# Attention stage of a fused attention and mixture-of-experts kernel: softmax scaling moved to the PSUM eviction, heads summed in PSUM

**Trace summary.** One profiled execution on the slowest core, in us unless ns is written; L12 is line 12 of the kernel. 1 busy time (PEld: TensorE's weight loads), 2 busy tenths in 40 slices (PEclk: granted clock), 3 DMA queues, 4 the chain that ended last, 5 costly groups with the idle time before them and its releaser, 6 DMA issues. The chain is left out here.

```text
span 913.1 us, 16982 instructions
## 1 busy us (share of the span) xinstructions
PE 704.9 (77%) x5122; PEld 638.7 (70%) x5122; DVE 713.8 (78%) x1460; ACT 418.1 (46%) x736; POOL 454.7 (50%) x378
## 2 busy tenths in 40 slices
PE   2701279999999999999999998688999999980000
PEld 2600268988989889898898987587999999970000
DVE  6999768999999998999989998564656556554655
ACT  2820156666656666566665666332433433420000
POOL 1445566777777777777777776100000000007775
PEclk9755599999999999999999999798999999995555
DMA  9990100000000000000000000387898888963443
GB/s 307 378 340 28 69 24 18 19 22 18 19 17 17 20 17 21 17 17 18 17 22 17 17 17 17 104 258 237 265 274 260 266 271 266 271 198 109 122 122 108
DMA packets 87627, 105.58 MB, mean 116 GB/s; under 512 B 8369, under 2 KB 83122, under 8 KB 87218
## 3 DMA queue, kind: packets, MB, share of 16 engines
q1 hardware_dynamic: 61922, 71.06, 24.9%
q0 software_dynamic: 6144, 16.79, 5.9%
q10 hardware_dynamic: 19536, 17.44, 5.6%
HBM read 61.22 MB, written 44.04 MB: 115 GB/s over the span
## 5 line engine op out<-in xcount | busy, mean ns | idle before, releaser
L856 ACT ACTIVATE w_f<-ps_s 128x1024 f32<-128x1024 f32 x64 | 65.7, 1026 | 157.8 <-PE ps_s L731 157.8
L1017 POOL TENSOR_TENSOR pair_lo<-pair_f,pair_hi 128x512 fp32r<-128x512 f32 x64 | 106.1, 1658 | 51.4 <-ACT pair_hi L883 51.4
L1314 DVE TENSOR_TENSOR he<-ps_gu,gate_e 64x256 f32<-64x256 f32 x128 | 54.6, 427 | 87.8 <-ACT gate_e L1263 86.9
L1377 POOL TENSOR_TENSOR pace<-minus_half 128x1 f32<-128x1 f32 x12 | 2.8, 234 | 236.9 <-DVE slot_now L1392 236.7
L938 DVE TENSOR_TENSOR w_lo<-w_f,w_hi 128x1024 fp32r<-128x1024 f32 x64 | 88.7, 1386 | 24.2 <-ACT w_hi L864 24.2
L1031 POOL TENSOR_TENSOR q_scale<-q_var,minus_half 128x4 f32<-128x4 f32 x64 | 67.8, 1060 | 46.7 <-DVE q_var L956 45.2
L1014 POOL TENSOR_TENSOR pair_f<-w_f 128x512 f32<-128x512 f32 x64 | 85.4, 1334 | 5.2 <-ACT w_f L856 2.9
L729 PE MATMUL ps_acc<-wo_hi,ot_hi 128*128 128x256 f32 x256 | 77.3, 302 | 1.8 <-DVE attn_out L987 1.8
L729 PE MATMUL ps_q<-wq_hi,xs_hi 128*128 128x256 f32 x256 | 77.6, 303 | 0.0
L731 PE MATMUL ps_q<-wq_hi,xs_lo 128*128 128x256 f32 x256 | 72.9, 285 | 0.0
L730 PE MATMUL ps_q<-wq_lo,xs_hi 128*128 128x256 f32 x256 | 72.9, 285 | 0.0
(11 more groups left out here) (215 smaller groups left out, 2270.1 us busy)
## 6 DMA issues: line engine op xcount, KB each, us to landing
we<-w_expert SPq DMA_DIRECT2D x128, 192.0 KB, 3.1
slot_x<-zeros SPq DMA_DIRECT2D x16, 1024.0 KB, 10.7
x_in<-slot_x SPq DMA_DIRECT2D x64, 256.0 KB, 3.8
slot_y<-y_out ACTq DMA_DIRECT2D x64, 256.0 KB, 3.7
x_sb<-x SPq DMA_DIRECT2D x8, 256.0 KB, 5.7
attn_out<-wq SPq DMA_DIRECT2D x1, 2048.0 KB, 12.6
wo_raw<-wout SPq DMA_DIRECT2D x1, 2048.0 KB, 18.0
x_back<-x SPq DMA_DIRECT2D x1, 2048.0 KB, 12.2
```

The costliest lines, as they stand in the source:

```text
L856: nc.scalar.activation(w_f[:, :, :], ps_s[:, :, :], ACT.Exp).then_inc(w_ready, 1)
L1017: nc.gpsimd.tensor_tensor(pair_lo[:, :], pair_f[:, :], pair_hi[:, :].bitcast(F32), ALU.subtract).then_inc(pair_lo_ready, 1)
```

**Timings so far.**

| | before |
|---|---|
| median of 3 runs | 918.1 us (914.34 to 920.6) |
| the profiled execution, its own time | 914.96 us |
| its span | 913.1 us |
| PE, PEld busy | 704.9 us (77%), 638.7 us (70%) |
| DVE (VectorE) busy | 713.8 us (78%) |
| ACT (ScalarE) busy | 418.1 us (46%) |
| POOL (GpSimd) busy | 454.7 us (50%) |
| granted TensorE clock, mean | 0.897 |

**Computes.**

```python
xn = layernorm(x)
s = attn(xn)            # below
g = silu(ffn(xn))       # top 4 of 64 experts, and two shared experts
out = x + s * g

def attn(x):            # 16 heads of 128, one k and one v shared by all heads
    xn = layernorm(x) * g_norm
    q, (k, v) = xn @ Wq, split(xn @ Wkv)
    q, k = l2norm(q * 16) * 4, l2norm(k) * 4
    attn = softmax(q @ k.T)
    return layernorm((attn @ v per head, side by side) @ Wout) * g_out
```

**Modification.** The softmax sums of a unit are taken ahead of its attention product, and their reciprocals are made on 4 rows of 128 instead of on 128 partitions of 4 columns. Four DMAs spread each row over the 128 partitions, and VectorE multiplies the attention product by them as it leaves PSUM (`ot_f`). ScalarE and VectorE split `ot_f` in SBUF. The output projections of all 16 heads of a sequence are accumulated in PSUM, and ScalarE copies the result once a sequence; the scaling and adding by VectorE and the copy and the transpose of the sums are gone. On DVE the scaled q (`q_norm`) moves from the end of a step to behind the multiplication of the next, and on ScalarE `pair_hi` moves behind `qt_hi`. The squares of q are four ScalarE instructions with an accumulated sum in place of one and a VectorE reduction. `ps_av` has two buffers, `ps_acc` one. Two thirds of the shared weights, loaded during attention before, are loaded at the start of the expert stage.

```diff
-        sh_raw = sbuf(whole, "sh_raw", [P, WS])
+        sh_first = sbuf(whole, "sh_first", [P, KC * SHC])
...
-        ps_av = psum(work_ps, "ps_av", [P, PAIR])
+        ps_av = psum(work_ps, "ps_av", [P, 2, PAIR])
-        ps_acc = psum(work_ps, "ps_acc", [P, 2, TT, D])
+        ps_acc = psum(work_ps, "ps_acc", [P, TT, D])
...
             @block.sync
...
+                        sp.wait_ge(rec_ready, u - 2)
+                        for c in range(QT):
+                            sp.dma_start(rec_b[:, i, c * P:(c + 1) * P], bcast(rec_rows[c:c + 1, i, :].unsqueeze(1), [1, P, P])).then_inc(rec_spread[i], 16)
...
             @block.tensor
...
                     if live(b, hp, 3):
 
-                        pe.wait_ge(w_lo_ready, u - 2)
-                        pe.wait_ge(w_hi_ready, u - 2)
...
-                        for j in range(TT):
-                            last = mm3(ps_av[:, :], v_hi[:, j, :], v_lo[:, j, :], w_hi[:, i, j, :], w_lo[:, i, j, :], j == 0, j == TT - 1)
-                        last.then_inc(av_done, 1)
...
                                 last = nc.tensor.matmul(sum_rows, pick_row[:, c, :], w[:, c * P:(c + 1) * P],
                                                         start=(c == 0 and w is pair_hi), stop=(c == QT - 1 and w is pair_lo))
                         last.then_inc(sums_done, 1)
+
+                        pe.wait_ge(w_lo_ready, u - 2)
+                        pe.wait_ge(w_hi_ready, u - 2)
...
+                        if live(b, hp, 5):
+                            pe.wait_ge(otf_ready, u - 4)
+                        i = (hp + 1) % 2
+                        for j in range(TT):
+                            last = mm3(ps_av[:, i, :], v_hi[:, j, :], v_lo[:, j, :], w_hi[:, i, j, :], w_lo[:, i, j, :], j == 0, j == TT - 1)
+                        last.then_inc(av_done, 1)
...
-                    if live(b, hp, 3):
-                        pe.wait_ge(sums_copied, u - 2)
-                        nc.tensor.transpose(sum_turned, w_sums[:, :], ident[:, :]).then_inc(sums_turned, 1)
...
+                        if unit == 0 and not first(b):
+                            pe.wait_ge(acc_copied, b)
                         for h in range(2):
+                            head = 2 * unit + h
                             for t in range(TT):
                                 cols = slice(h * N + t * P, h * N + (t + 1) * P)
-                                last = mm3(ps_acc[:, h, t, :], ot_hi[:, i, cols], ot_lo[:, i, cols], wo_hi[:, 2 * unit + h, :], wo_lo[:, 2 * unit + h, :], True, True)
+                                begin, end = head == 0 and t == 0, head == HEADS - 1 and t == TT - 1
+                                nc.tensor.matmul(ps_acc[:, t, :], ot_hi[:, i, cols], wo_hi[:, head, :], start=begin, stop=False, skip_group_check=True)
+                                nc.tensor.matmul(ps_acc[:, t, :], ot_hi[:, i, cols], wo_lo[:, head, :], start=False, stop=False, skip_group_check=True)
+                                last = nc.tensor.matmul(ps_acc[:, t, :], ot_lo[:, i, cols], wo_hi[:, head, :], start=False, stop=end, skip_group_check=True)
                         last.then_inc(proj_done, 1)
...
             @block.scalar
...
+                    act.wait_ge(proj_done, HP * b)
+                    nc.scalar.activation(batch_rows(b - 1, 0, TT), ps_acc[:, :, :], ACT.Copy).then_inc(acc_copied, 1)
...
+                    if live(b, hp, 4):
+                        act.wait_ge(otf_ready, u - 3)
+                        if live(b, hp, 6):
+                            act.wait_ge(proj_done, u - 5)
+                        nc.scalar.activation(ot_hi[:, hp % 2, :], ot_f[:, :], ACT.Copy).then_inc(ot_hi_ready, 1)
                     if live(b, hp, 2):
                         act.wait_ge(s_done, u - 1)
...
-                        nc.scalar.activation(ot_hi[:, (hp + 1) % 2, :], ps_av[:, :], ACT.Copy).then_inc(ot_hi_ready, 1)
...
-                        nc.scalar.activation(w_sums[0:QT, :], sum_rows, ACT.Copy).then_inc(sums_copied, 1)
...
-                        act.wait_ge(pair_ready, u - 1)
-                        nc.scalar.activation(pair_hi[:, :], pair_f[:, :], ACT.Copy).then_inc(pair_hi_ready, 1)
...
                         nc.scalar.activation(qt_hi[:, (hp + 1) % 2, :], ps_t[:, :], ACT.Copy).then_inc(qt_hi_ready, 1)
+                    if live(b, hp, 2):
+
+                        act.wait_ge(pair_ready, u - 1)
+                        if live(b, hp, 3):
+                            act.wait_ge(sums_done, u - 2)
+                        nc.scalar.activation(pair_hi[:, :], pair_f[:, :], ACT.Copy).then_inc(pair_hi_ready, 1)
...
-                        nc.scalar.activation(q_sq[:, :, :], ps_q[:, :, :, :].rearrange("p t h d -> p (t h) d"), ACT.Square).then_inc(qsq_ready, 1)
+                        for th in range(QT):
+                            last = nc.scalar.activation(q_sq[:, th, :], ps_q[:, th // 2, th % 2, :], ACT.Square, accum_out=q_sum[:, th:th + 1])
+                        last.then_inc(qsq_ready, 1)
...
             @block.vector
...
+                    if live(b, hp, 4):
+
+                        i = hp % 2
+                        dve.wait_ge(av_done, u - 3)
+                        dve.wait_ge(rec_spread[i], 16 * QT * (HP // 2 * b + hp // 2 - 1))
+                        nc.vector.tensor_tensor(ot_f[:, :], ps_av[:, i, :], rec_b[:, i, :], ALU.mult).then_inc(otf_ready, 1)
+                    if live(b, hp, 1):
+                        dve.wait_ge(qscale_ready, u)
...
+                                                bcast(q_scale[:, :].unsqueeze(2), [P, QT, DH]), ALU.mult).then_inc(qnorm_ready, 1)
+                    if live(b, hp, 4):
+                        dve.wait_ge(ot_hi_ready, u - 3)
+                        nc.vector.tensor_tensor(ot_lo[:, hp % 2, :], ot_f[:, :], ot_hi[:, hp % 2, :].bitcast(F32), ALU.subtract).then_inc(ot_lo_ready, 1)
+                    if live(b, hp, 3):
+                        dve.wait_ge(sums_done, u - 2)
+                        nc.vector.reciprocal(rec_rows[:, (hp + 1) % 2, :], sum_rows).then_inc(rec_ready, 1)
...
-                        nc.vector.tensor_reduce(q_sum[:, :], q_sq[:, :, :], AX_X, ALU.add).then_inc(q_link, 1)
...
-                        nc.vector.reciprocal(w_rec[:, (hp + 1) % 2, :], sum_cols).then_inc(rec_ready, 1)
...
-                                    nc.vector.scalar_tensor_tensor(rows, ps_acc[:, h, t, :], scale, rows, ALU.mult, ALU.add).then_inc(head_added, 1)
-                                else:
-                                    dve.wait_ge(head_added, TT * v + t + 1)
-                                    nc.vector.scalar_tensor_tensor(rows, ps_acc[:, h, t, :], scale, rows, ALU.mult, ALU.add).then_inc(unit_added, 1)
-                    if started(b):
-                        dve.wait_ge(qscale_ready, u + 1)
...
-                                                bcast(q_scale[:, :].unsqueeze(2), [P, 4, DH]), ALU.mult).then_inc(qnorm_ready, 1)
...
             @block.sync
             def _(sp):
+                for k in range(1, 3):
+                    sp.dma_start(sh_raw[k], w_shared[:, SH_PARTS[k]]).then_inc(sh_loaded[k], 16)
                 for i in range(2):
                     sp.wait_ge(rows_sent[i], 16 * SEND * B)
```

More of the change, by code:

```diff
@@ L568, in build @@
         pick_row = sbuf(work, "pick_row", [P, QT, QT], F32R)
-        q_sq = sbuf(work, "q_sq", [P, 4, DH])
+        q_sq = sbuf(work, "q_sq", [P, QT, DH])
         q_sum = sbuf(work, "q_sum", [P, 4])
@@ L584, in build @@
         pair_lo = sbuf(work, "pair_lo", [P, PAIR], F32R)
-        w_sums = sbuf(work, "w_sums", [P, P])
-        w_rec = sbuf(work, "w_rec", [P, 2, QT])
+        rec_rows = sbuf(work, "rec_rows", [QT, 2, P])
+        rec_b = sbuf(work, "rec_b", [P, 2, PAIR])
+        ot_f = sbuf(work, "ot_f", [P, PAIR])
         ot_hi = sbuf(work, "ot_hi", [P, 2, PAIR], F32R)
@@ L596, in build @@
         ps_s = psum(work_ps, "ps_s", [P, TT, PAIR])
-        ps_av = psum(work_ps, "ps_av", [P, PAIR])
+        ps_av = psum(work_ps, "ps_av", [P, 2, PAIR])
         ps_sum = psum(work_ps, "ps_sum", [P, 512])
-        ps_acc = psum(work_ps, "ps_acc", [P, 2, TT, D])
+        ps_acc = psum(work_ps, "ps_acc", [P, TT, D])
         sum_rows = ps_sum[0:QT, 0:P]
-        sum_turned = ps_sum[:, P:2 * P]
-        sum_cols = ps_sum[:, P:P + QT]
+        ps_kv = ps_av[:, 0, :].rearrange("p (t n) -> p t n", t=TT)
         pick_set = sem("pick_set")
@@ L620, in build @@
         qsq_ready = sem("qsq_ready")
-        q_link = sem("q_link")
         qsum_ready = sem("qsum_ready")
@@ L636, in build @@
         sums_done = sem("sums_done")
-        sums_copied = sem("sums_copied")
-        sums_cleared = sem("sums_cleared")
-        sums_turned = sem("sums_turned")
         rec_ready = sem("rec_ready")
+        rec_spread = [sem(f"rec_spread{i}") for i in range(2)]
+        otf_ready = sem("otf_ready")
         ot_hi_ready = sem("ot_hi_ready")
@@ L643, in build @@
         proj_done = sem("proj_done")
```

(100 more changed lines are left out.)

**Outcome.** Run time went up by 53.9%.

The kernel after takes 1412.57 us (median of 4 runs, 1408.15 to 1416.72) beside 918.5 us of the kernel before (4 runs): a ratio of 1.539, 95% interval 1.532 to 1.546. That is 494 us more.

What follows compares the result with a forecast made beforehand. TensorE was to become the bound in attention: at most 24 us of gain, 16 to 18 after expected losses, less about 4 us at the expert stage, about 13 us in sum; 905 us predicted, between 889 and 922.

Steps and rivals of the forecast that it cites:

- a unit's reciprocals pass through a DMA before VectorE can go on: Attention stage: one of four expected losses, together about half a wait a unit; the DMA had no size of its own.
- three other small losses: Attention stage: three more ScalarE instructions for squares, a hardly shorter chain to scaled q, less slack for pair sums' low part.
- its strongest way to lose: Attention stage: spreading DMAs over 5 us hold up VectorE, q comes late, a unit lengthens 0.2 us, to about 935 us.
- 13 us forecast in all: Whole kernel: the gain left by 16 to 18 us in attention and about 4 us lost at the expert stage's start.
- TensorE's waits: Attention stage: idle time at the scores' weight loads, 6.0 us over 22 units, 0.27 us each, taken as the gain.
- Half a wait a unit: Attention stage: the part of the gain expected back, half a wait a unit or so, leaving 16 to 18 us.
- its 24: Attention stage: the most to gain, TensorE's waits with the transpose of the sums, 0.37 us a unit over 64 units.
- 16 to 18: Attention stage: us of gain left after about half a wait a unit is lost again.
- 0.1 us more: VectorE in attention: the added time a unit for a longer reciprocal, about 0.1 us.
- 1.8: VectorE in attention: us less work per unit, taking it off the limit at about 5.3 us a unit.
- the shared weights ahead of the experts' first rows: Expert stage's start: 1 MB of shared weights ahead of the rows on the same queue costs about 4 us more.

**Why the forecast of 905 us was wrong.**

**The main cause.** Each of the four spreading DMAs of a unit reads one row, in one partition of SBUF (the core's on-chip memory of 128 partitions), 128 times. Such reads came out at 27 GB/s, so that the four, 256 KB in all, landed 11.5 us after the reciprocals, and VectorE, in program order, could neither multiply nor go on to the scaled q until then. A unit went from 7.1 to 14.6 us; 63 x 7.52 = 474 of the 494 us are that, and nearly all of the rest is the last two spreads of the stage, with nothing to overlap them. With as many DMAs of the same size reading 128 different rows the kernel took 918.6 us, as long as before the change; with no DMAs at all 908.4 us (both leave out the scaling by the softmax sums).

**The step that failed** is the size of one term. The forecast said that a unit's reciprocals pass through a DMA before VectorE can go on, and put this, with three other small losses, at about half of TensorE's present wait. It did name the mechanism, as its strongest way to lose: DMAs of over 5 us, VectorE held up in order, a unit 0.2 us longer, 935 us in all. They took 11.5 us and a unit grew by 7.5. Two things were missing. The first is the loop: reciprocal 0.94 us, spread 11.47 us, and 2.00 us of product, scaled q and low part until the next reciprocal. It closes on VectorE and the DMAs alone, so a unit can't be shorter than the spread plus 2.9 us. By an estimate from these figures, from 4.2 us of spread upward (7.1 - 2.9) every microsecond of it costs 64 us of the kernel, and a spread of 5 us would have cost 0.8 us a unit and not 0.2. A run in which the DMAs read rows 0 to 7 bears the loop out: a spread of 7.20 us there (409.55 to 416.75 us) goes with 10.14 us from one product to the next. The second is the rate. The forecast gave the spread, 256 KB a unit, neither a size nor a rate, and none of the rows read then showed a DMA whose reads all come from one partition: elsewhere in the kernel before the DMA engines moved up to 378 GB/s in a slice.

**Where the narrow place is.** Two runs read eight rows 16 times each in place of one row 128 times, and differ only in which eight. Rows 0 to 7 gave a flat 50 GB/s and 1127.4 us; rows 0, 4, 8, up to 28 gave bursts of up to 182 GB/s and 928.8 us. So neighbouring partitions share a way out of SBUF, and one row got the rate of one such way only, though the DMA engines were busy 50 to 90% for these 27 GB/s. The Trainium skill has a rule that bears on this, on the page SBUF — State Buffer, in Door 1: The DMA port swizzle: DMA bandwidth depends on how many of the 16 SBUF ports the partitions reach, partitions 0 to 3 lie on one port and measured 27.6 GB/s there. The traces agree: 27 GB/s from one row of these, and about 50 GB/s from rows 0 to 7, which the page puts on two ports.

**VectorE's order** makes it worse but isn't the cause. With the reciprocal moved ahead of the product, so that a spread had a step longer, the kernel took 1178.3 us and a unit 11.0 us: 234 of the 494 us come back. The slow spread keeps the rest, in a loop of two units through reciprocal, spread, scaled q and TensorE's work from that q to the sums (22.26 us).

**The clock** is a consequence. The granted TensorE clock fell from 1.00 to 0.75 in the attention stage, where TensorE, idle some 6 us of every unit before the transposes of q, spends part of its time at the lower of its two levels (1.2 and 2.4 GHz): in the turn from 603 to 617 us its matmuls of 128x256 took 0.42 us at first and 0.28 us from 605.78 us on. It costs nothing in this kernel, since TensorE is not in its loop.

**What was right.** The rest of the change did about what the forecast said of it. VectorE was the limit with TensorE close by; without the DMAs VectorE fell from 77.0 to 65.3 us of 80, TensorE stayed at 98%, and a unit went from 7.12 to 6.94 us: 63 x 0.18 = 11 us, beside 13 us forecast in all. That the two lie so close is in part luck, since terms of that sum were off. The forecast took TensorE's waits from the idle time of the weight loads ahead of the scores (6.0 us over 22 units, 0.27 us each), where the matmuls of that line had idled only 2.9 us, 0.13 us each. Half a wait a unit, which it expected to lose again, is 8.6 us and would have left 15 us of its 24, not 16 to 18. The reciprocal on 4 rows of 128 takes 0.94 us where that on 128 rows of 4 took 0.18; the forecast gave it 0.1 us more, so VectorE lost 1.2 us of work a unit and not 1.8. And the shared weights ahead of the experts' first rows were to cost about 4 us, for which no row was given; TensorE's wait at the first transposes there went from 5.24 to 6.66 us, 1.4 us.

**What to carry to other kernels.**

Before a small transfer is put between two engines, look at where its reads come from: a DMA that repeats one SBUF row on all partitions runs at the rate of one way out of SBUF (27 GB/s here, 11.5 us for 256 KB), and the same packets from rows spread over the partitions take 1.9 us each to land. Then write down the loop that a transfer closes, with every instruction that stands in order behind its wait; the length of that loop, not the busy share of any engine, sets the time, and here it would have shown that a spread over 4 us loses. Free time on the engine that was the limit is worth only what the next engine had been waiting: VectorE lost 12 of 80 us of work, and the kernel without the DMAs gained 1%.

**What the runs showed of the hardware beside this.**

The reciprocal of 512 numbers took 0.94 us as 4 partitions of 128 and 0.18 us as 128 partitions of 4; a product of 128 partitions of 512 took 0.68 us.

Some of VectorE's instructions on SBUF alone are far shorter after the change: the copy of 128 x 256 rows for the scatter took 1.38 us (median of 16) before and 0.29 us in the kernel without the DMAs, and the scaling of the attention result by `g_out` 2.01 and 0.68 us (medians of 8). In the rows read, a long scaling stands beside GpSimd's sum of the two halves of the exponentials (326.08 to 328.10 us beside 326.23 to 327.54 us), and a short one does not (325.05 to 325.73 us, while GpSimd computes the scale of q). Whether that is the reason was not tried.
